# Two neighbouring score tiles in one exponential, in the last 14 of 128 steps of an attention kernel

### What is the reference?

```python
q = _split_heads(query @ q_w.T + q_b, h) / scale
k = _split_heads(query @ k_w.T + k_b, h)
v = _split_heads(query @ v_w.T + v_b, h)
scores = jnp.einsum('bhqd,bhkd->bhqk', q, k)
attn = jax.nn.softmax(scores.astype(jnp.float32), axis=-1).astype(query.dtype)
ctx = jnp.einsum('bhqk,bhkd->bhqd', attn, v)
...
x = x + _L0_attn_ref(xn, ...) + _L0_ffn_ref(xn, ...)
```

### What does the change do?

From step 114 on, a step's two score tiles go to two neighbouring banks, banks 3 and 4 in the even steps and banks 0 and 1 in the odd ones, and bank 2 is no longer used. ACT waits for both tiles and takes their 1024 columns in one exponential, ahead of what it does between the halves (`save`, `read_rows`). TensorE fills a pair of banks once the pair's last exponential is done. Up to step 113 the ring of three banks stays as it was.

```diff
--- before.py
+++ after.py
@@ -98,6 +98,9 @@
 
 
 
+PAIR_BANKS = ((NEB, NEB + 1), (0, 1))
+
+
 def unit_at(t):
 
     return t + STEPS + LEAD if t + STEPS + LEAD < NMAX else None
@@ -110,18 +113,24 @@
 
 def ring_order():
 
-    order = []
-    for t in range(NSTEP):
-        order += [(t, 2 * t), (t, 2 * t + 1)]
-    used, bank_of, after = {b: -1 for b in range(NEB)}, {}, {}
-    for k, (t, n) in enumerate(order):
-        if t == TAIL:
-            for b in (NEB, NEB + 1):
-                used.setdefault(b, -1)
-        b = min(used, key=lambda c: (used[c], c))
-        bank_of[n], after[n] = b, order[used[b]][1] if used[b] >= 0 else None
-        used[b] = k
+    bank_of, after = {}, {}
+    for n in range(2 * TAIL):
+        bank_of[n], after[n] = n % NEB, n - NEB if n >= NEB else None
+    last = {b: max(n for n in range(2 * TAIL) if bank_of[n] == b) for b in range(NEB)}
+    for t in range(TAIL, NSTEP):
+        pair = PAIR_BANKS[(t - TAIL) % 2]
+        for half, b in enumerate(pair):
+            bank_of[2 * t + half] = b
+        before = [last[b] for b in pair if b in last]
+        after[2 * t] = after[2 * t + 1] = max(before) if before else None
+        for b in pair:
+            last[b] = 2 * t + 1
     return bank_of, after
+
+
+def exps_to(n):
+
+    return n + 1 if n < 2 * TAIL else 2 * TAIL + n // 2 - TAIL + 1
 
 
 def program(nc, io):
@@ -250,6 +259,10 @@
 
             b = bank_of[n]
             return psE[:, b, :] if b < NEB else psM[:, 1, b - NEB, :]
+
+        def ring_pair(t):
+
+            return psE[:, 0:2, :] if bank_of[2 * t] == 0 else psM[:, 1, :, :]
 
         def rows_at(h):
 
@@ -710,12 +723,18 @@
 
             for t in range(NSTEP):
                 h, s = divmod(t, STEPS)
+                if t >= TAIL:
+                    n = 2 * t
+                    act.wait_ge(scores_ready, n + 2)
+                    act.wait_ge(pv_done, (n - NPB) // 2 + 1)
+                    act.activation(probs[:, n % NPB:n % NPB + 2, :], ring_pair(t), ACT.Exp).then_inc(exp_done, 1)
                 for half in range(2):
                     n = 2 * t + half
-                    act.wait_ge(scores_ready, n + 1)
-                    if n >= NPB:
-                        act.wait_ge(pv_done, (n - NPB) // 2 + 1)
-                    act.activation(probs[:, n % NPB, :], ring(n), ACT.Exp).then_inc(exp_done, 1)
+                    if t < TAIL:
+                        act.wait_ge(scores_ready, n + 1)
+                        if n >= NPB:
+                            act.wait_ge(pv_done, (n - NPB) // 2 + 1)
+                        act.activation(probs[:, n % NPB, :], ring(n), ACT.Exp).then_inc(exp_done, 1)
                     if half == 0 and s == PV_LAG - 1 and h and h % 2 == 0:
                         save(h // 2 - 1)
                     if half == 0 and s == VISIT and h + 1 < H:
@@ -846,7 +865,7 @@
             def take_bank(n):
 
                 if bank_after[n] is not None:
-                    pe.wait_ge(exp_done, bank_after[n] + 1)
+                    pe.wait_ge(exp_done, exps_to(bank_after[n]))
 
             def visit(h):
                 pe.wait_ge(cut_ready, h + 1)
@@ -901,7 +920,7 @@
             def products(u):
 
                 h, s = divmod(u, STEPS)
-                pe.wait_ge(exp_done, 2 * (u + 1))
+                pe.wait_ge(exp_done, exps_to(2 * u + 1))
                 first, last = h % 2 == 0 and s == 0, h % 2 == 1 and s == STEPS - 1
                 if s == VISIT - PV_LAG + 1 and h + 1 < H:
                     pe.wait_ge(m_rows_ready, h + 2)
```

### What did one profiled run look like?

How to read it: one execution, slowest core, us unless ns; L and a number is a source line. 1 busy time by engine, 2 the same in 40 slices (tenths; PEclk the granted TensorE clock), 3 DMA queues, 4 the chain that set the end, 5 groups by cost and what they waited for, 6 DMA issues and landing times.

```text
span 199.0 us, 4869 instructions; the slowest of 8 cores (197.6 to 199.0 us)
## 1 busy us (share of the span) xinstructions
PE 188.7 (95%) x1759; PEld 74.5 (37%) x1759; DVE 173.4 (87%) x223; ACT 162.9 (82%) x324; POOL 87.5 (44%) x230
## 2 busy tenths in 40 slices
PE   6997889988999999999999999999999999998992
PEld 6864633355333333333333333233333333332342
DVE  4698599987899999999999999999999999954514
ACT  4186633326899999999999999999999999999972
POOL 1460393975725273428334632734283336322002
PEclk9999999999999999999999999999999999999999
DMA  6753469970050405324150000000000000000001
GB/s 142 152 189 64 123 184 280 271 176 15 1 122 3 117 5 130 67 61 90 47 112 12 13 5 2 1 18 3 3 6 13 2 1 16 1 0 18 2 3 53
DMA packets 12780, 12.56 MB, mean 63 GB/s; under 512 B 2484, under 2 KB 11668, under 8 KB 12756
## 3 DMA queue, kind: packets, MB, share of 16 engines
q1 hardware_dynamic: 11588, 12.01, 23.8%
q0 software_dynamic: 1024, 0.11, 0.4%
q10 hardware_dynamic: 144, 0.13, 0.2%
HBM read 7.29 MB, written 4.19 MB: 58 GB/s over the span
## 4 chain that ended last, share of the span: by engine, by line
PE 76%; SPq 10%; DMA 5%; ACT 3%; issue 2%; DVE 2%; POOL 1%; POOLq 0%; ACTq 0%
PE psO L918 34%; PE psM L842 18%; PE psE L898 15%; SPq L298 8%; PE psO L783 3%; DMA kM<-k_slots 2%; ACT probs L718 2%; DMA qM<-m_rows 2%; SPq L311 1%; PE psM L766 1%; PE psE L748 1%; SPq L307 1%; DMA k_slots<-parts 1%; PE psM L926 1%; PE psM L898 1%
## 5 line engine op out<-in xcount | busy, mean ns | idle before, releaser
L573 DVE TENSOR_REDUCE pmax<-psM 128x1 f32<-128x1024 f32 x128 | 147.2, 1218 | 4.4 <-PE psM L842 4.0
L718 ACT ACTIVATE probs<-psE 128x512 f32<-128x512 f32 x244 | 130.0, 598 | 7.2 <-PE psE L898 4.2
L918 PE MATMUL psO<-probs,v_aug 128*30 128x256 f32 x1024 | 81.2, 390 | 0.9 <-ACT x L709 0.3
L898 PE MATMUL psE<-qM,kM 51*128 51x512 bf16 x244 | 51.1, 379 | 0.7 <-DMA qM<-m_rows 0.5
L842 PE MATMUL psM<-kM,qM 48*128 48x512 bf16 x256 | 49.2, 386 | 2.1 <-DMA kM<-k_slots 1.6
L449 POOL DMA_DIRECT2D qM<-m_rows x32 | 18.7, 585 | 45.4 <-ACT m_rows L688 45.4
L918 PEld LDWEIGHTS psO<-probs,v_aug 128*30 128x30 f32 x1024 | 20.2, 106 | 35.8 <-issue 27.0
L842 PEld LDWEIGHTS psM<-kM,qM 48*128 48x128 bf16 x256 | 12.3, 92 | 50.8 <-issue 41.3
L898 PEld LDWEIGHTS psE<-qM,kM 51*128 51x128 bf16 x244 | 21.6, 94 | 15.3 <-ACT probs L718 8.9
L411 POOL TENSOR_SCALAR rowmax<-pmax 128x1 f32<-128x1 f32 x64 | 17.4, 278 | 21.4 <-DVE pmax L573 20.4
L441 POOL TENSOR_TENSOR sums<-x 30x256 f32<-30x256 f32 x12 | 8.7, 725 | 0.9
(11 more groups left out here) (127 smaller groups left out, 148.4 us busy)
## 6 DMA issues: line engine op xcount, KB each, us to landing
kM<-k_slots SPq DMA_DIRECT2D x32, 96.0 KB, 3.0
qM<-q_slots SPq DMA_DIRECT2D x16, 96.0 KB, 2.8
k_slots<-parts SPq DMA_DIRECT2D x4, 336.0 KB, 3.5
x<-in_x SPq DMA_DIRECT2D x4, 256.0 KB, 5.6
k_slots<-parts SPq DMA_DIRECT2D x4, 224.0 KB, 3.5
w_ffn<-in_w_ffn SPq DMA_DIRECT2D x1, 834.0 KB, 9.8
qM<-m_rows POOLq DMA_DIRECT2D x32, 3.0 KB, 1.7
k_slots<-parts SPq DMA_DIRECT2D x4, 112.0 KB, 4.1
```

The source lines that it names most:

```text
L573: dve.tensor_reduce(pmax[:, h % 2, qt, c:c + 1], psM[:, m % 2, :, :], AX.XY, ALU.max).then_inc(m_done, 1)
L718: act.activation(probs[:, n % NPB, :], ring(n), ACT.Exp).then_inc(exp_done, 1)
L898: pe.matmul(ring(n), kM[rows, h, s * P:(s + 1) * P], qM[rows, h, :], start=True, stop=True).then_inc(scores_ready, 1)
L918: mm = pe.matmul(tiled(psO[32 * g:32 * g + VROWS, 0:HQ]), v_aug[:, key_tile(s, half), h // 2, w0:w0 + VROWS], share(probs[:, (2 * u + half ...
```

### How long did it take before?

| | before |
|---|---|
| device time, median of 3 | 201.14 us (201.14, 410.42, 200.34) |
| span of the profiled execution (its own device time isn't listed apart) | 199.0 us, cores 197.6 to 199.0 us |
| TensorE busy | 188.7 us (95%) |
| VectorE busy | 173.4 us (87%) |
| ACT busy | 162.9 us (82%) |
| GpSimd busy | 87.5 us (44%) |
| granted TensorE clock | 0.998 to 1.000 on the eight cores |
| exponentials, 128x512, line 718 | 598 ns each from `psE` (x244), 605 ns from `psM` (x12) |
| step 114's scores start at | 177.12 us |
| last exponential | 191.61 to 192.20 us |

### What did the forecast say?

The prediction took the end (steps 114 to 127) as bound by the maxima rows' transfer, then gapless TensorE at 0.89 us a step, then the last exponential. Terms +0.38 - 0.07, about +0.3 us, gave 201.4 us, range 200.5 to 202.3.

### Faster or slower?

About level: a run takes 0.35% more time than it did.

| | before | after |
|---|---|---|
| device time, median | 201.03 us (10 runs) | 201.44 us (10 runs, 201.29 to 202.10) |
| ratio after / before | | 1.0035, 95% interval 1.0023 to 1.0047 |
| profiled execution, device time / span | not listed / 199.0 us | 201.29 / 199.4 us |
| ACT, line of the pair exponential | two of 598 ns | one of 1041 ns (`psE`), 1033 ns (`psM`) |
| last store's issue on ACT's queue, all eight cores | 0.37 us | 1.23 to 1.39 us |

The account below looks back on a forecast made before the run.

Parts of the forecast that it names:

- The late copy: Step 115: copy of head 15's maxima rows stands behind the whole pair, starts 0.38 to 0.45 us later, less 0.05, delaying step 120.
- What the pairs give back: Steps 120 to 127: exponential savings hidden behind TensorE; only the last exponential shows, about 0.07 us earlier.
- the 0.02 to 0.05 estimated: Each pair from step 114: one exponential's fixed start cost saved, 0.02 to 0.05 us, so a pair takes 0.90 to 0.94.
- The ring of two pairs: Steps 114 to 127: a pair's banks free about when TensorE comes; steps 116 to 119 have up to 0.5 us room.
- The rival forecast of 204 us: Stricter ring makes TensorE and ACT take turns, 0.2 us a step over 14 steps; slower by over 2% had chance 0.03.
- The sum on record: Whole kernel: +0.38 us for the later copy, -0.07 us for the last exponential, about +0.3 us.

### Why was the prediction right in its time, and wrong in its terms?

The forecast was 201.4 us (+0.3 us, range 200.5 to 202.3), slightly slower within 2%; measured were 201.44 us and 1.0035, or +0.5 us by the mean span. The time came out of a sum with one term missing and one too small, so that it landed this close is luck.

**The main cause of the slowdown was missing.** The change takes 28 instructions out of ACT's stream (14 exponentials and 14 waits). A block of ACT's instructions that used to be fetched at 186.94 us is now fetched at 196.09 us, beside ACT's last store. That store's issue takes 1.24 us and not 0.37, and the end stretch, from ACT's first copy after the last products to the end of the span, takes 6.48 and not 6.03 us, on the mean of eight cores: 0.45 us of the 0.54 by which the profiled run is longer. It is shown from both sides. The kernel before with nothing but 28 redundant waits left out had a store of 1.23 to 1.44 us and a mean span 0.55 us longer. The changed kernel with 28 instructions added where ACT is idle had 0.37 us again and a mean span 0.26 us shorter, which is half of the 0.53 us that the change had cost. The prediction read only what stands between step 114 and the last exponential and took the rest as fixed.

The Trainium skill, page "Runtime: NRT & Kernel Launch", section "Instruction fetch mechanics", says that an engine fetches its stream in blocks of 16 KiB, 256 instructions, ahead of use, and calls the cost of a boundary "mostly hidden". The packets on ACT's queue are half that size in this trace (q14 has 10 packets with 0.08 MB in the whole span; q8, another instruction queue, has 14 with 0.23 MB). In the kernel before the boundary was hidden; in the kernel after it wasn't.

**The late copy: right in size, wrong in route.** The prediction had the copy of the maxima rows 0.38 to 0.45 us later, less 0.05; measured 0.38. It sent the delay through the transfer to step 120. The trace shows it entering earlier, at the products of step 114, which wait 0.55 us for the copy instead of 0.17; the transfer left the chain of the slowest core. As all of TensorE's later work moves with those products, the outcome is alike. With the late copy alone, 0.48 us later, the stretch of steps 114 to 127 (from ACT's accumulator copy of step 113 to its first copy after the last products) took 15.68 us on most cores and not 15.37, +0.31.

**What the pairs give back: too small.** The prediction had ACT hidden behind TensorE in steps 120 to 127, so that "only the last exponential shows, about 0.07 us earlier". That step failed. It was read on the slowest core, where TensorE had waited for the maxima rows and ACT had caught up meanwhile: there the time from the start of step 127's scores to the first copy after the products fell only from 2.27 us (190.69 to 192.96) to 2.23. On a core without that wait ACT was itself the path. The chain of waits of the kernel before on core 3, steps 124 to 127 (start us, us, what):

```profile
186.63 0.68 ACT probs L718
...
187.58 0.61 ACT probs L718
...
188.53 1.05 ACT probs L718 x3
...
189.97 0.83 ACT probs L718
```

ACT needed 0.95 us a step here (186.63 to 187.58) where TensorE needs 0.89, and the last products had to wait for it: on this core the same time was 2.50 us before (189.05 to 191.55) and is 2.23 after (190.15 to 192.38). A pair takes 0.90 us, at the lower edge of the 0.90 to 0.94 forecast; that is 0.06 us less than two exponentials, just above the 0.02 to 0.05 estimated. With it TensorE sets the pace. In all, pairs and ring gave back 0.20 us of the stretch (15.68 us with the late copy alone, 15.48 in the changed kernel), not 0.07.

**The ring of two pairs: right, as far as the traces show.** TensorE keeps 0.89 us a step from 116 on, apart from the projections and waits for the rows, in both kernels. The rival forecast of 204 us, TensorE and ACT in turns, isn't in the trace. The ring was not run without the pairs.

The measured sum is +0.31 - 0.20 (steps 114 to 127, most cores) + 0.45 (the end) = +0.56 us. The sum on record, +0.38 - 0.07 = +0.31, landed close because it gave too little credit to the pairs and left out a larger cost.

With the store and the copy both put right (step 115 as two exponentials, and 26 short copies early in the kernel that bring the stream back to its old length) the mean span was still 0.24 us above before, where the two stretches add up to +0.06. In that profiled run all eight cores waited for the maxima rows. What the two stretches leave out lies ahead of step 113, where this kernel differs by its 26 early copies alone, and one profiled run needn't be the mean of the others; the cause of this rest stays open.

### What carries over to other kernels?

After a change of some tenths of a microsecond, look also where nothing was edited. The number of instructions in an engine's stream, redundant waits among them, set here where its instruction blocks were fetched, and the fetch beside the last store cost 0.45 us. Before blaming or praising an edit, make a twin that changes the stream's length alone, by instructions put where the engine is idle. When two operations are merged, ask what stood between them: here a copy that TensorE needed moved back by half of the merged operation, and that cost 0.31 us where the merging gave 0.20. And read the path on more cores than the slowest: that one had a wait which hid what the change was worth on the others.

### What did the runs show of the hardware that was not expected?

- A store's issue on ACT's queue took 1.23 to 1.44 us where a fetch of its instructions came just ahead of it, against 0.37 to 0.38 us on the 48 cores of the six profiles in which it came earlier. The data landed 2.6 us after the start of the issue and not 1.8, but the span's end came only 0.45 us later. What hides the rest stays open, as does what exactly the issue waits for.
- Four fulfilled waits behind each of 14 exponentials, 28 more instructions for ACT, made steps 114 to 127 0.41 us longer (15.89 against 15.48 us on most cores), 15 ns an instruction on average.
- The same 3 KB transfers of the maxima rows took 2.6 to 3.05 us where a core waited for them, and the number of cores that waited differed from one profiled run to the next. In the changed kernel this wait is the whole difference between the cores in these steps: from the start of step 120's scores all eight take another 9.30 us.
